# Ten zero products ahead of the projections, and two value projections ahead of the first maxima

### What is the reference?

```python
q = (x @ Wq + bq).reshape(b, s, h, dh)      # 1024 tokens, 16 heads of 8
k = (x @ Wk + bk).reshape(b, s, h, dh)
v = (x @ Wv + bv).reshape(b, s, h, dh)
scores = jnp.einsum('bihd,bjhd->bhij', q, k) * scale * lam[None, :, None, None]
attn = jax.nn.softmax(scores, axis=-1)
out = jnp.einsum('bhij,bjhd->bihd', attn, v)
```

### What does the change do?

Two more zero products stand ahead of the projections. Value projections 0 and 1 stand ahead of the first maxima, where five zero products stood; projections 2 and 3 follow maxima 2 and 4, where 0 and 1 stood, and nothing follows maxima 7 and 8. The first half of the values is staged after `exceed(2)` instead of `exceed(4)`. VectorE converts `bias_sel` and `ident16` before it makes `k_minus`, and the zero products at step 0 go from six to one.

```diff
--- before.py
+++ after.py
@@ -37,11 +37,11 @@
 TAIL = STEPS - M_AHEAD
 SHIFT_0 = 11
 STACK_3_AFTER, COPY_LAST = 6, 3
-V_AFTER = {2: (0,), 4: (1,), 7: (2,), 8: (3,), 11: (4,), 12: (5,), 13: (6,), 14: (7,)}
-WARM_UP, GN_WARM, LN_WARM = 8, 5, 6
+V_AFTER = {2: (2,), 4: (3,), 11: (4,), 12: (5,), 13: (6,), 14: (7,)}
+WARM_UP, GN_WARM, LN_WARM = 10, 5, 6
 IDLE_BANK = 4
 
-STACK_WARM, START_WARM = (2, 8, 1, 5), 6
+STACK_WARM, START_WARM = (2, 8, 1), 1
 STEP_WARM = 2
 E_RING = 9
 M_RING = 3
@@ -465,7 +465,7 @@
                 exceed(n)
                 if n == COPY_LAST:
                     stack_copy(3)
-                if n == 4:
+                if n == 2:
                     stage_values(0)
                 elif n == 5:
                     shift_out(0)
@@ -532,12 +532,12 @@
             third_part(2)
             v.wait_ge(z["proj_ps"], 4)
             v.tensor_scalar(q32[:, 3, :], ps[:, PROJ_BANK[3], :], lam[:, 5:6], lam[:, 6:7], ALU.mult, ALU.add).then_inc(z["q32_last"], 1)
-            v.wait_ge(z["picked"], 3)
-            v.tensor_scalar(k_minus[:], k_stack[:, 0, 512:1024], -1.0, None, ALU.mult).then_inc(z["k_minus"], 1)
             v.wait_ge(z["ld_small"], 16)
             v.wait_ge(z["ld_ident"], 16)
             v.tensor_copy(bias_sel[:], sel32[:]).then_inc(z["idents"], 1)
             v.tensor_copy(ident16[:], ident[:]).then_inc(z["idents"], 1)
+            v.wait_ge(z["picked"], 3)
+            v.tensor_scalar(k_minus[:], k_stack[:, 0, 512:1024], -1.0, None, ALU.mult).then_inc(z["k_minus"], 1)
 
             def maximum(u):
 
@@ -706,6 +706,21 @@
                     m = mm(ps[:, bank, :], pick[:, PROJ[proj][0], part, :], parts[0:2 * DH, proj, part, :], start=(part == 0), stop=(part == 2))
                 m.then_inc(z["picked_ps"], 1)
 
+            def project_v(n):
+
+                o = ps[:, O_BANK + n // 4, (n % 4) * P:(n % 4 + 1) * P]
+                if n == 0:
+                    pe.wait_ge(z["ld_vo"], 16)
+                    pe.wait_ge(z["bias_in"], 16 * 3)
+                    pe.wait_ge(z["picked"], 1)
+                    pe.wait_ge(z["idents"], 2)
+                if n == 4:
+                    pe.wait_ge(z["picked"], 4)
+                mm(o, xT[:, n * P:(n + 1) * P], w_attn[:, 2, :], start=True, stop=False)
+                m = mm(o, bias_sel[:], bias_of(bias_rows, "L0_attn_bv"), start=False, stop=True)
+                if n % 4 == 3:
+                    m.then_inc(z["vps"], 1)
+
             def maxima(b):
 
                 u, r = divmod(b, TILES)
@@ -800,31 +815,17 @@
             first_stack(1)
             keep_warm(STACK_WARM[2], PICKS[2][1])
             first_stack(2)
+            project_v(0)
+            project_v(1)
             pe.wait_ge(z["rest"], 3)
             pe.wait_ge(z["q32"], 1)
-            keep_warm(STACK_WARM[3], SLOT_BANK[0])
             pe.wait_ge(z["picked"], 3)
             maxima(0)
             pe.wait_ge(z["q32_last"], 1)
             maxima(1)
 
-            def project_v(n):
-
-                o = ps[:, O_BANK + n // 4, (n % 4) * P:(n % 4 + 1) * P]
-                if n == 0:
-                    pe.wait_ge(z["ld_vo"], 16)
-                    pe.wait_ge(z["bias_in"], 16 * 3)
-                if n == 4:
-                    pe.wait_ge(z["picked"], 4)
-                mm(o, xT[:, n * P:(n + 1) * P], w_attn[:, 2, :], start=True, stop=False)
-                m = mm(o, bias_sel[:], bias_of(bias_rows, "L0_attn_bv"), start=False, stop=True)
-                if n % 4 == 3:
-                    m.then_inc(z["vps"], 1)
-
             for b in range(2, HEAD):
                 maxima(b)
-                if b == 2:
-                    pe.wait_ge(z["idents"], 2)
                 if b == STACK_3_AFTER:
                     first_stack(3)
                 if b == SHIFT_0:
```

### What did one profiled run look like?

One profiled execution on the slowest core, in us unless ns is written; L12 is line 12 of the kernel. 1 busy time (PEld: TensorE's weight loads), 2 busy tenths in 40 slices (PEclk: granted clock), 3 DMA queues, 4 the chain that ended last, 5 costly groups with the idle time before them and its releaser, 6 DMA issues.

```text
span 274.6 us, 6757 instructions; the slowest of 8 cores (271.5 to 274.6 us)
## 1 busy us (share of the span) xinstructions
PE 261.8 (95%) x2464; PEld 124.4 (45%) x2464; DVE 217.4 (79%) x436; ACT 208.5 (76%) x458; POOL 73.0 (27%) x129
## 2 busy tenths in 40 slices
PE   7999999999999999999999999999898999999991
PEld 2433332222222322222232333366566887899990
DVE  0648899999999999999999982146987738988762
ACT  2747699999999999999999999912589936756410
POOL 8032000000030352243213310004876401623001
PEclk9999999999999999999999999999999999999999
DMA  5374115334776000000000000000920000376200
GB/s 151 122 229 157 51 34 168 75 121 127 190 176 183 3 4 1 3 1 4 3 1 3 0 3 4 1 2 10 302 56 2 4 4 0 101 242 237 81 0 19
DMA packets 19976, 19.72 MB, mean 72 GB/s; under 512 B 2996, under 2 KB 17028, under 8 KB 19940
## 3 DMA queue, kind: packets, MB, share of 16 engines
q1 hardware_dynamic: 19224, 18.83, 23.2%
q10 hardware_dynamic: 720, 0.46, 0.6%
HBM read 15.64 MB, written 3.31 MB: 69 GB/s over the span
## 4 chain that ended last, share of the span: by engine, by line
PE 74%; issue 10%; DVE 6%; ACT 5%; DMA 3%; POOL 1%; SPq 0%; POOLq 0%; DVEq 0%; ACTq 0%
PE ps L772 23%; PE ps L751 14%; PE ps L728 9%; PE ps L685 3%; PE ps_w L1360 2%; PE ps L693 2%; PE ps_w L1307 2%; PE ps_e L1782 2%; DMA w_attn<-in_w_attn 2%; PE ps_w L1326 1%; PE ps_w L1377 1%; DMA q_stack<-shiftT 1%; PE ps_e L1765 1%; PE ps_e L1769 1%; PE ps_e L1766 1%
## 5 line engine op out<-in xcount | busy, mean ns | idle before, releaser
L585 DVE TENSOR_REDUCE neg_parts<-ps 128x2 f32<-128x1024 f32 x112 | 128.6, 1214 | 2.1 <-PE ps L728 1.9
L486 ACT ACTIVATE e_ring<-ps 128x512 f32<-128x512 f32 x224 | 121.6, 595 | 6.9 <-PE ps L751 5.0
L772 PE MATMUL ps<-e_ring,v_stage 128*32 128x256 f32 x1024 | 81.2, 391 | 0.8 <-ACT o_raw L454 0.8
L751 PE MATMUL ps<-q_stack,k_stack 50*128 50x512 bf16 x256 | 49.7, 386 | 0.5 <-DVE neg_parts L585 0.3
L728 PE MATMUL ps<-k_stack,q_stack 48*128 48x512 bf16 x256 | 48.5, 379 | 0.9 <-ACT m_over L441 0.5
L772 PEld LDWEIGHTS ps<-e_ring,v_stage 128*32 128x32 f32 x1024 | 20.5, 108 | 42.5 <-ACT e_ring L486 31.0
L751 PEld LDWEIGHTS ps<-q_stack,k_stack 50*128 50x128 bf16 x256 | 12.3, 92 | 51.3 <-DVE neg_parts L585 28.8
L339 POOL CAST shift<-neg_top 128x8 bf16<-128x8 f32 x15 | 2.9, 191 | 105.7 <-DVE neg_top L555 96.0
L1616 ACT ACTIVATE silu<-ps_e 128x256 f32<-128x256 f32 x32 | 12.3, 385 | 14.6 <-PE ps_e L1769 14.5
L1765 PE MATMUL ps_e<-h2T_hi,w_hi 128*128 128x256 f32 x48 | 17.7, 368 | 0.0
L728 PEld LDWEIGHTS ps<-k_stack,q_stack 48*128 48x128 bf16 x256 | 14.2, 93 | 7.3 <-issue 1.7
(11 more groups left out here) (229 smaller groups left out, 380.4 us busy)
## 6 DMA issues: line engine op xcount, KB each, us to landing
w_raw<-in_L_ffn_W_up SPq DMA_DIRECT2D x6, 512.0 KB, 7.7
share_all<-share_rows SPq DMA_DIRECT2D x6, 512.0 KB, 5.5
w_down<-in_L_ffn_W_down SPq DMA_DIRECT2D x4, 512.0 KB, 5.8
qk_rows<-parts SPq DMA_DIRECT2D x4, 384.0 KB, 3.0
k_stack<-qk_rows SPq DMA_DIRECT2D x14, 96.0 KB
q_stack<-qk_rows SPq DMA_DIRECT2D x12, 96.0 KB
qk_rows<-parts SPq DMA_DIRECT2D x4, 256.0 KB, 3.3
parts<-in_L_ffn_W_up SPq DMA_DIRECT2D x4, 256.0 KB, 5.6
```

Of the source, the lines that this page charges most:

```text
L486: nc.scalar.activation(e_ring[:, i % E_RING, a, :], ps[:, BANK_OF["s", i, a], :], ACT.Exp).then_inc(z["e_done"], 1)
L585: v.tensor_reduce(neg_parts[:].rearrange("p r t c a -> p (r t c) a")[:, at, :], m_slot(b), AX.X, ALU.max, negate=True).then_inc(z["m_read" ...
L751: m = mm(ps[:, bank, :], k_stack[rows, pair, kt * P:(kt + 1) * P], q_stack[rows, pair, 512 * qc:512 * qc + 512], start=True, stop=True)
L772: m = mm(ps[row:row + 32, bank, at:at + 256].rearrange("p (t q) -> p t q", t=2), v_stage[:, kt, 2 * V_ORDER.index(pair) + a, :], e, start= ...
```

### What were the times without the change?

| | |
|---|---|
| time, median of 3 runs | 275.65 us (275.11 to 276.9) |
| the profiled execution: its own time | 276.44 us |
| the profiled execution: span of its slowest core, core 2 | 274.6 us |
| spans of cores 0 to 7 | 273.0, 272.4, 274.6, 271.5, 274.0, 271.8, 271.8, 274.4 us |
| busy on core 2 | PE 95%, DVE 79%, ACT 76%, POOL 27% |

### What was expected?

TensorE was taken to bound the work up to the first maxima, VectorE's reductions from 31.84 us on. Gains of 1.8 (clock), 0.2 (staging) and 0.2 us (step 0) summed to 2.2 us: 273.4 us, range 272.1 to 274.8.

### Faster or slower?

The edit cost 1.8% of the run time.

The changed kernel takes 281.25 us (median; the runs of before beside it 276.27 us). The ratio to the kernel before is 1.0181, 95% interval 1.0145 to 1.0216: slower by 1.8%, where 273.4 us was forecast. The medians are over four executions of each kernel; the ratio leaves out those in which a whole die ran slowly at a lower clock or the time was over 1.5% above the fastest of the same kernel. The profiled execution took 281.09 us, its slowest core, core 5, 279.3 us.

What follows compares the result with a forecast made beforehand.

Steps and rivals of the forecast that it cites:

- an even exchange: Ahead of the first maxima: two value projections (about 1.1 us) replace five zero products (1.25 us), so no net time.
- Staging the values earlier: On ScalarE: staging the values sooner mostly moves its 0.7 us of work; 0.2 us of gain allowed.
- Ten zero products bring the clock's rise forward: Start, TensorE: gap before projections closes on every core; first maximum at 16.05 us instead of 17.88, gain 1.8 us.
- What is won there stays won: From first projection to the end: time gained before the first maximum carries through to the span, 1.8 us.
- Five fewer zero products at step 0: TensorE at 31.17 us: 1.2 us less work, but VectorE had waited only 0.16 us there, so 0.2 us gain.
- The way to the other side: Late cores' clock rises no earlier, projections start 0.29 us later, staging delays stack copy up to 0.7 us: 276.6 us.
- the sum: Whole kernel: gains of 1.8, 0.2 and 0.2 us add to 2.2 us, giving 273.4 us.

### Why was the prediction wrong?

The kernel was forecast at 273.4 us, from 275.65 before, and took 281.25.

- **The main cause of the outcome** is TensorE's clock, which falls to its lower level (granted clock 0.50, 1.2 GHz instead of 2.4) in the middle of the first maxima. In the profiled execution five of eight cores lost it after 20 us, the slowest from about 25.9 to 43 us, and four lost it for about 3.4 us from 15 or 16 us on. What starts the long fall is a stream with more holes: two value projections less between blocks 7 and 10, and a wait of 0.60 to 0.96 us for the stack copy. Of the 0.96 us, 0.37 come from ScalarE staging the values first: 0.59 us are left with the staging put back. TensorE was busy 4.5 to 5.1 of the 6 us from 19 to 25 us, where it had been busy 5.6 to 5.7. With eight zero products at the start and six at step 0 as before, and all the rest of the change, all eight cores fell in the profiled execution and the kernel took 279.37 us beside 276.32. With nine zero products put into those holes it took 276.70, and with five more ahead of the first maxima 276.27 us beside 276.75, without a fall on any core.
- **The step that failed** is "an even exchange": two value projections for five zero products ahead of the maxima, priced by duration (1.1 against 1.25 us), and nothing at all set against the two projections that leave the blocks 7 and 8. In time the exchange was even: 1.27 us on core 2 in both kernels. But the zero products and the projections behind blocks 7 and 8 also held the clock, and the forecast counted them as time only. With the five put back in addition, the short fall disappeared from all cores and the long one stayed on seven (280.11 us): the larger loss is at blocks 7 to 10, which the forecast did not price. With projections 2 and 3 and the staging put back there, six of eight cores had no long fall, but two had one, and the kernel still took 281.10 us. Then the two projections were missing behind blocks 2 and 4 instead, which may be why, but no run shows it.
- **Staging the values earlier "mostly moves its 0.7 us", a gain of 0.2 us.** It pushed the stack copy back; the wait ahead of block 8 is 0.96 us on core 2 of the changed kernel, where nothing over 0.28 us is seen on TensorE between 19 and 25 us on core 2 before. Putting only the staging back shortened it to 0.59 us and did not help (281.24 us).
- **Ten zero products bring the clock's rise forward and the first maximum to about 16.05 us.** The mechanism was right: with that edit alone the first maxima of all cores stood at 15.1 to 16.3 us, where four cores had stood at 16.2 to 17.9 before. That the gap ahead of the projections closes on every core was not quite so: one core of the changed kernel still waited 0.38 us. And the term was mis-sized. The first maximum of the slowest core came 1.7 us earlier (16.16 against 17.88), but its span was only 1.0 us shorter (273.6 against 274.6), and the medians differ by 1.0 us (275.34 and 276.32), which the interval does not separate from nothing. "What is won there stays won" held for 1.0 us of 1.7; the rest was given back behind the first maximum, and why was not found.
- **Five fewer zero products at step 0, a gain of 0.2 us.** No gain was seen. They are not what starts the fall: with six there, it began ahead of step 0 on seven cores. It ended at 33 to 35 us instead of 35 to 43.
- **The way to the other side** was sought in the start of the work (a clock that rises no earlier, 276.6 us). That a clock once up could come down again was not among the ways considered.

Without the fall the sum would have been near. The two cores that kept the clock took 256.2 and 256.3 us from the first maximum to the end, and the latest first maximum of the changed kernel stood at 15.77 us; with the 1.8 us by which the time exceeds the span (281.09 - 279.3) that gives about 273.9 us, an estimate from two cores. The fourteen zero products that kept the clock on all cores gave none of that: 276.27 us beside 276.75.

The Trainium skill, page "TensorE: Matmul & The Clock Gate", section "A second HAM failure mode: psum-queue depth-cycling", tells of a kernel in which TensorE idles so briefly and so often between groups of products that its clock swings between the two levels. The traces here agree in that no long pause is needed: the longest single wait between 15 us and the long fall was 0.96 us.

Left open: why cores with the same order part ways. In the changed kernel cores 2, 6 and 7 were each busy 4.5 us of the 6 from 19 to 25 us; 6 fell, 2 and 7 did not.

### What carries over to other kernels?

A zero product that seems to cost its duration may be what holds TensorE's clock; before it, or real work, is moved out of a stretch with waits, look at what is left there and at how much half a clock would cost behind it. Price that case as the other side: here removed filler was worth tenths of a microsecond, and the falls cost the slowest core 7.5 us (3.7 + 3.8, against a core that kept its clock). And put the zero products into the waits first: nine, four of them where the stack copy was awaited, removed the long fall from all cores of the profiled execution, for 0.7 to 2.1 us more from the first maximum to the end on the cores without a fall.

### What was not expected of the hardware?

- Once down, the clock can stay down although TensorE is busy all the time: on core 5 of the changed kernel it was busy 5.77, 6.00 and 6.00 us of three stretches of 6 us, and the granted clock was 0.58, 0.50, 0.50. The start of the program was different: on core 2 of the changed kernel ten zero products took 3.61 us in all, where eight had taken 3.60 before, so the last of them already ran at full speed.
- The fall is decided per core and per execution. With projections 2 and 3 put back behind blocks 7 and 8, six cores had spans of 271.6 to 273.0 us and two took 278.2 and 278.7, in one execution.
- The first zero products ran at 0.45 us each (eight in 3.60 us), about twice the later pace of 0.23 us, while the profile gives a granted clock of 1.00 for that stretch.
